# Penalty stage with a carried row and with the choice of experts inside it; ties marked by ScalarE instead of GpSimd

**Profile.** One profiled execution on the slowest core, in us unless ns is written; L12 is line 12 of the kernel. 1 busy time (PEld: TensorE's weight loads), 2 busy tenths in 40 slices (PEclk: granted clock), 3 DMA queues, 4 the chain that ended last, 5 costly groups with the idle time before them and its releaser, 6 DMA issues. The chain is left out here.

```text
span 851.8 us, 15923 instructions; the slowest of 8 cores (844.3 to 851.8 us)
## 1 busy us (share of the span) xinstructions
PE 693.2 (81%) x5756; PEld 448.0 (53%) x5756; DVE 520.1 (61%) x1757; ACT 423.9 (50%) x1001; POOL 88.5 (10%) x80
## 2 busy tenths in 40 slices
PE   4967798757569999999999997678699698859885
PEld 2432232213346666666666665256588556734773
DVE  4548999998985655546565563367863257335542
ACT  1039999985236565656656563042200145334542
POOL 1300000005620000000000000000000034004220
PEclk9976976757589999999999999757655589768885
DMA  3100000000000000000000000020000000021000
GB/s 89 46 26 12 13 26 25 13 0 10 1 1 10 2 11 2 10 5 7 11 1 11 1 2 2 0 82 2 4 3 2 10 21 2 0 81 30 1 1 7
DMA packets 11485, 12.40 MB, mean 15 GB/s; under 512 B 3976, under 2 KB 8848, under 8 KB 11408
## 3 DMA queue, kind: packets, MB, share of 16 engines
q1 hardware_dynamic: 11408, 11.39, 4.8%
HBM read 11.25 MB, written 0.13 MB: 13 GB/s over the span
## 5 line engine op out<-in xcount | busy, mean ns | idle before, releaser
L850 ACT ACTIVATE prob<-prob,nmax 128x256 f32<-128x256 f32 (+7 forms) x128 | 98.8, 772 | 93.7 <-DVE nmax L762 93.6
L284 ACT ACTIVATE yT<-pen,cand 128x1024 bf16<-128x1024 f32 (+1 forms) x124 | 114.2, 924 | 0.6
L762 DVE CUSTOM_DVE_ANT_0 prob<-ps,pen 128x256 f32<-128x256 f32 (+7 forms) x128 | 91.2, 753 | 33.3 <-PE ps L666 32.6
L686 PE MATMUL ps<-ident,prob 128*128 128x128 f32 x576 | 84.3, 286 | 16.9 <-ACT pT L862 16.9
L666 PE MATMUL ps<-kT,qT 64*128 64x512 f32 (+3 forms) x384 | 82.6, 544 | 8.3 <-DVE nmax L762 8.2
L702 PE MATMUL ps<-pT,v 128*64 128x128 f32 x1152 | 78.7, 282 | 12.3 <-DVE pT L774 11.1
L702 PEld LDWEIGHTS ps<-pT,v 128*64 128x64 f32 x1152 | 63.2, 139 | 46.8 <-ACT pT L862 25.0
L686 PEld LDWEIGHTS ps<-ident,prob 128*128 128x128 f32 x576 | 63.0, 143 | 37.6 <-ACT pT L862 22.6
L774 DVE COPY pT<-ps 128x128 f32<-128x128 f32 (+3 forms) x96 | 47.0, 489 | 51.8 <-PE ps L686 51.1
L310 DVE TENSOR_SCALAR_CACHE_REDUCE yT<-pen,cand 128x640 bf16<-128x640 f32 (+2 forms) x93 | 62.5, 697 | 0.4
L862 ACT ACTIVATE pT<-ps 128x512 f32<-128x512 f32 (+2 forms) x96 | 51.6, 537 | 5.9 <-PE ps L686 5.2
(11 more groups left out here) (353 smaller groups left out, 1328.7 us busy)
## 6 DMA issues: line engine op xcount, KB each, us to landing
pack<-in_packs SPq DMA_DIRECT2D x9, 256.0 KB, 2.8
wst<-in_qkv_packs SPq DMA_DIRECT2D x8, 192.0 KB, 2.3
wqkv<-in_wqkv SPq DMA_DIRECT2D x2, 768.0 KB, 6.0
srelu<-in_rope SPq DMA_DIRECT2D x2, 512.0 KB, 3.6
w<-in_w SPq DMA_DIRECT2D x2, 341.0 KB, 3.1
xp<-in_x SPq DMA_DIRECT2D x1, 512.0 KB, 4.2
wprojT<-in_wprojT SPq DMA_DIRECT2D x1, 512.0 KB
wo<-in_wo SPq DMA_DIRECT2D x2, 256.0 KB, 7.3
```

Source lines behind the costliest of these rows:

```text
L284: nc.scalar.activation(m.junk[:, joff(t):joff(t) + P * (t + 1)], m.pen[:, t, 0:P * (t + 1)], ACT.Sign, bias=m.candf[:, i:i + 1], scale=-1. ...
L686: ins = nc.tensor.transpose(m.ps[:, GB[g % 3], (k - k0) * P:(k - k0 + 1) * P], m.prob[:, u % 4, k * P:(k + 1) * P], m.ident[:])
L762: nc.vector.tensor_tensor_reduce(m.prob[:, u % 4, 0:w], m.psf[:, score_bank(t, h) * HALF:score_bank(t, h) * HALF + w], m.pen[:, t, 0:w], 1 ...
L850: nc.scalar.activation(m.prob[:, u % 4, 0:w], m.prob[:, u % 4, 0:w], ACT.Exp, bias=m.nmax[:, u % 4:u % 4 + 1], scale=-1.0, accum_out=m.esu ...
```

**Old kernel.**

| | us |
|---|---|
| time, median of 3 runs | 851.13 (850.22 to 853.02) |
| the profiled execution: its own time | 853.55 |
| the profiled execution: span of its slowest core (core 4) | 851.8 |
| spans of the eight cores | 844.3 to 851.8 |

**Task.**

```python
# attention: penalties from head 0, then the keys of each row are pruned
S = jnp.maximum(att[:, 0], 0.0)
keepS = (i[None, :] != 0) & (i[:, None] != i[None, :])
S = jnp.where(keepS[None], S, 0.0)
S_shifted = jnp.roll(S, 1, axis=-2).at[:, 0, :].set(0.0)
FF = jnp.cumsum(S_shifted, axis=-2)                 # running sum down the rows
att = att - FF[:, None]
FF_mod = jnp.where(causal[None], FF, jnp.inf)
sorted_idx = jnp.argsort(FF_mod, axis=-1)           # stable: among ties the lower key comes first
eff_k = jnp.minimum(memory_budget - 1, i + 1)       # 203 keys, or all of a shorter row
keep = ...                                          # the first eff_k of sorted_idx, and the diagonal
y = jax.nn.softmax(jnp.where(keep, att, -inf), axis=-1) @ v

# experts: which of them, and with what weight
logits = _l2norm(xf) @ _l2norm(gate_w).T
scores = jax.nn.sigmoid(logits)
topk_scores, topk_idx = jax.lax.top_k(scores, 8)
topk_w = topk_scores / jnp.sum(topk_scores, axis=-1, keepdims=True)
```

**Patch.** In the penalty stage the product with ones and GpSimd's running sum are gone. The last row of sums of a tile is carried instead: VectorE adds row 0 of tile t's sums to row 0 of tile t+1's relu (`carry`), the triangle (`before`) now includes the diagonal and a first column of ones, and the queries are stored one place later so that the rows come out shifted. Relu and the copy to `pen` move from VectorE to ScalarE, the mask of the diagonal block to GpSimd; VectorE writes row 0 of `pen` by itself (`first_row`). The choice of experts moves from the experts stage into the turns of this stage; in the experts stage only the turning and copy of the weights is left, and the search begins at once. In the attention stage ScalarE marks ties and sides (Sign, Square, Copy) for two tiles ahead of `keys(0)` and for the other tiles at the ends of its turns; GpSimd has no work there, and VectorE's steps are rewritten, with the first pair's `queries(0)` ahead of the second tile.

```diff
--- before.py
+++ after.py
...
-                nc.gpsimd.memset(m.past[:], 0.0).then_inc(past_ready, 1)
-
-                for t in range(NT - 1):
-                    w = P * (t + 1)
-                    pool.wait_ge(summed, t + 1)
-                    pool.wait_ge(past_ready, t + 1)
-                    nc.gpsimd.tensor_tensor(m.past[:, 0:w], m.past[:, 0:w], m.srelu[:, t % 2, 0:w],
-                                            ALU.add).then_inc(past_ready, 1)
+                nc.gpsimd.memset(m.qs[0:HD0, 0:1], 0.0).then_inc(zeroed, 1)
+                for buf in SROW:
+                    nc.gpsimd.memset(buf, 0.0).then_inc(zeroed, 1)
+                for t in range(NT):
+                    c = slice(0, P - 1) if t == 0 else slice(t * P - 1, t * P + P - 1)
+                    pool.wait_ge(relu_ready, t + 1)
+                    nc.gpsimd.tensor_tensor(SROW[t % 3][:, c], SROW[t % 3][:, c], m.below[:, (t == 0):P],
+                                            ALU.mult).then_inc(masked, 1)
...
+                def logits(t):
+                    nc.tensor.matmul(LOGITS[:, t * E0:(t + 1) * E0], m.xnT[:, t * P:(t + 1) * P],
+                                     m.gateT[:, 0:E0], start=True, stop=True).then_inc(logits_ready, 1)
+
+                pe.wait_ge(zeroed, 1)
+                pe.wait_ge(qk_ready, 4)
                 att(0)
+                att(1)
+                pe.wait_ge(gate_ready, 1)
                 for t in range(NT):
                     w = P * (t + 1)
-                    if t + 1 < NT:
-                        att(t + 1)
-                    pe.wait_ge(relu_ready, t + 1)
-                    pe.wait_ge(past_ready, t + 1)
+                    if t < 4:
+                        logits(2 * t)
+                        logits(2 * t + 1)
+                    pe.wait_ge(masked, t + 1)
+                    if t >= 1:
+                        pe.wait_ge(carried, carried_by(t - 1))
                     if t >= 2:
-                        pe.wait_ge(pen_ready, t - 1)
+                        pe.wait_ge(copied, copied_by(t - 2))
+                        pe.wait_ge(diag_ready, t - 1)
+                    if t == 5:
+                        pe.wait_ge(scored, 1)
                     for a in range(0, w, HALF):
                         b = min(w, a + HALF)
-                        bank = 4 + 2 * (t % 2) + a // HALF
-                        nc.tensor.matmul(m.ps[:, bank, 0:b - a], m.before[:], m.srelu[:, t % 2, a:b],
-                                         start=True, stop=False)
-                        ins = nc.tensor.matmul(m.ps[:, bank, 0:b - a], m.ones[:], m.past[:, a:b],
-                                               start=False, stop=True)
+                        ins = nc.tensor.matmul(m.ps[:, 4 + 2 * (t % 2) + a // HALF, 0:b - a], m.before[:],
+                                               SROW[t % 3][:, a:b], start=True, stop=True)
                     ins.then_inc(summed, 1)
+                    if t + 2 < NT:
+                        att(t + 2)
...
+            @block.scalar
+            def _(act):
+                nc.scalar.activation(m.gate_sq, m.gateT[:], ACT.Square).then_inc(sq_ready, 1)
+                for t in range(NT):
+                    nc.scalar.activation(m.silu[:, t // 4, (t % 4) * P:(t % 4 + 1) * P], m.xn[:, t, :], ACT.Square,
+                                         accum_out=m.rs8[:, t:t + 1]).then_inc(sq_ready, 1)
+                act.wait_ge(sq_ready, NT + 1)
+                nc.scalar.activation(m.rs8[:], m.rs8[:], ACT.Sqrt).then_inc(roots, 1)
+                act.wait_ge(gate_ss, 1)
...
+                def relu(t):
+                    act.wait_ge(att_done, t + 1)
+                    act.wait_ge(zeroed, min(t, 2) + 2)
+                    if t >= 3:
+                        act.wait_ge(summed, t - 2)
+                        act.wait_ge(pen_ready, t - 2)
+                    o = 2 * (t % 2) * HALF
+                    w = P * (t + 1)
+                    nc.scalar.activation(SROW[t % 3][:, 1:w - 1], m.psf[:, o + 1:o + w - 1], ACT.Relu,
+                                         scale=-1.0).then_inc(relu_ready, 1)
+
+                def copy(t):
+                    act.wait_ge(summed, t + 1)
+                    o = pen_bank(t)
+                    if t > 4:
+                        nc.scalar.activation(m.pen[:, t, HALF:t * P], m.psf[:, o + HALF:o + t * P],
+                                             ACT.Copy).then_inc(copied, 1)
+                    if t < 4:
+                        act.wait_ge(diag_ready, t + 1)
+                    elif t + 1 < NT:
+                        act.wait_ge(carried, carried_by(t) - 1)
+                    c = min(HALF, t * P)
+                    nc.scalar.activation(m.pen[:, t, 0:c], m.psf[:, o:o + c], ACT.Copy).then_inc(copied, 1)
+
+                relu(0)
+                relu(1)
+                for t in range(NT):
+                    if t:
+                        copy(t)
+                    if t + 2 < NT:
+                        relu(t + 2)
+                    if t == 3:
+                        act.wait_ge(scored, 1)
+                        nc.scalar.activation(m.score[:, :, 0:E0], m.score[:, :, 0:E0], ACT.Sigmoid).then_inc(scores_ready, 1)
...
+                def carry(t):
+                    o = pen_bank(t - 1)
+                    dve.wait_ge(masked, t + 1)
+                    for a, b in ((1, min(HALF, t * P)), (HALF, t * P)):
+                        if a < b:
+                            if a == HALF:
+                                dve.wait_ge(copied, copied_by(t - 2) + (t > 5))
+                            nc.vector.tensor_tensor(SROW[t % 3][0:1, a:b], m.psf[0:1, o + a:o + b],
+                                                    SROW[t % 3][0:1, a:b], ALU.add).then_inc(carried, 1)
+
+                def diagonal(t):
+                    o = pen_bank(t) + t * P
+                    if t > 4:
+                        dve.wait_ge(copied, copied_by(t) - 1)
+                    nc.vector.tensor_tensor(m.pen[:, t, t * P:(t + 1) * P], m.psf[:, o:o + P], m.later[:],
+                                            ALU.add).then_inc(diag_ready, 1)
+
+                def first_row(t):
+                    dve.wait_ge(diag_ready, t + 1)
+                    if t:
+                        dve.wait_ge(copied, copied_by(t))
+                        dve.wait_ge(carried, carried_by(t - 1))
+                    else:
+                        dve.wait_ge(masked, 1)
+                    nc.vector.tensor_copy(m.pen[0:1, t, 0:t * P + 1], SROW[t % 3][0:1, 0:t * P + 1]).then_inc(pen_ready, 1)
+
                 for t in range(NT):
-                    w = P * (t + 1)
+                    dve.wait_ge(summed, t + 1)
                     if t + 1 < NT:
-                        relu(t + 1)
-                    dve.wait_ge(summed, t + 1)
-                    o = (4 + 2 * (t % 2)) * HALF
+                        carry(t + 1)
+                    diagonal(t)
                     if t:
-                        ch.add(nc.vector.tensor_copy(m.pen[:, t, 0:t * P], m.psf[:, o:o + t * P]))
-                    nc.vector.tensor_tensor(m.pen[:, t, t * P:w], m.psf[:, o + t * P:o + w], m.later[:],
-                                            ALU.add).then_inc(pen_ready, 1)
+                        first_row(t - 1)
+                    if t == 3:
+                        dve.wait_ge(logits_ready, NT)
+                        nc.vector.tensor_tensor(m.score[:, :, 0:E0], LOGITS.rearrange("p (t e) -> p t e", e=E0),
+                                                bcast(m.rs8[:].unsqueeze(2), P, NT, E0), ALU.mult).then_inc(scored, 1)
+                    if t == 4:
+                        dve.wait_ge(scores_ready, 1)
+                        for k in range(NT):
+                            ch.add(nc.vector.max(m.top8[:, k, :], m.score[:, k, 0:E0]))
+                    if t == 5:
+                        ch.hold()
+                        for k in range(NT):
+                            ch.add(nc.vector.match_replace(m.rest[:, k, :], m.top8[:, k, :], m.score[:, k, 0:E0], -1.0))
+                    if t == 6:
+                        ch.hold()
+                        ch.link(nc.vector.scalar_tensor_tensor(out=m.rest[:], in0=m.rest[:], scalar=0.0,
+                                                               in1=m.score[:, :, 0:E0], op0=ALU.is_lt, op1=ALU.mult))
+                        ch.link(nc.vector.tensor_reduce(m.rs8b[:], m.rest[:], AX, ALU.add))
+                        ch.link(nc.vector.reciprocal(m.rs8b[:], m.rs8b[:]))
+                        ch.add(nc.vector.tensor_tensor(m.score[:, :, 0:E0], m.rest[:],
+                                                       bcast(m.rs8b[:].unsqueeze(2), P, NT, E0), ALU.mult))
+                first_row(NT - 1)
...
-        nc.gpsimd.tensor_scalar(same, pen, thr, None, ALU.is_equal).then_inc(self.same_ready, 1)
...
-        nc.gpsimd.tensor_tensor(pen, pen, drop, ALU.add).then_inc(self.dropped, 1)
```

(151 more changed lines are left out.)

47 lines of the change are left out of this document (12 added, 35 removed).

**Effect.** The edit saved 1.4% of the run time.

The changed kernel takes 841.95 us (median; 840.84 to 842.0 in the undisturbed runs) against 850.67 us before; the ratio is 0.9864, interval 0.9818 to 0.9911. It is faster by 8.7 us by these medians and by 11.6 us by the ratio, roughly half of the 20 us that were forecast. 841.95 us lies 2 us beyond the upper end of the range; the ratio, taken from the 851.13 us of before, gives 839.6 us, just inside it.

What follows compares the result with a forecast made beforehand. Stages are separated by barriers, so the three changed stretches all lie on the path and what each loses, the span loses. Gains of 5 + 8.5 + 7, about 20.5 us, gave 830.5 us, range 823 to 840.

Steps and rivals of the forecast that it cites:

- The penalty stage was to win 5 us: Penalty stage: first to last sum about 21 us instead of 28, with 2 us more tail; 5 us gained.
- The choice of experts was to win 8.5 us by moving: Experts stage: ScalarE's search begins at once, spending only 1.2 us on copies of the weights; about 8.5 us gained.
- The first pair of heads was to win 7 us: Attention, first pair: VectorE loses the BIG product and GpSimd's interruptions, ScalarE marks in idle time; about 7 us gained.
- The slower kernel of 858 us: First pair reloads ScalarE's tables every turn and new hand-offs eat the penalty stage's gain: 858 us; slower given 0.03.
- The rest stays: The later pairs and the second layer: stay as they are.

Runs made afterwards that it cites:

- the kernel with the ties alone: The kernel before with only the new handling of ties (marks by ScalarE, no GpSimd), penalties and choice of experts as before; 848.8 and 854.8 us in two executions.

**Why the prediction was right or wrong.**

The main cause of the shortfall: in the penalty stage the granted clock of TensorE fell to half on 4 of 8 cores, at 23 to 24 us, and stayed there for some 20 us. In a second profile of the same work 2 of 8 cores fell. Those cores reach the search 9.6 us after the others (54.2 against 44.6 us on average) and do not make it up, and the slowest core is the time. The prediction took every product of the new stage at full clock, as the trace of before had shown it there until 44 us.

- *The penalty stage was to win 5 us: 21 us in place of 28 from the first sum to the last, and 2 us more of copies after it.* That is the step that failed, and on half of the cores only. With the clock at 1.00 it held and gave more: from the first sum to the last it took 20.3 us on core 1, and the copies after it grew by 0.6 us; the stage ended 7 us sooner than on the slowest core before (43.3 against 50.3 us), on most others more, since some of the old ones had the half clock around the last sum. On a core with the fall the first to the last sum took 30.1 us, against 28 before, so the stage gained nothing and ended 3 us later than on the slowest core before (53.4 against 50.3 us).
- *Why the clock fell.* The product with ones took TensorE real time, and without it the start of the stage holds less of TensorE's work. With every sum issued twice the fall was on 1 of 8 cores. With only the sums of tiles 0 to 2 doubled and the wait ahead of the first scores filled it was on none, the search began at 45.8 to 47.5 us everywhere, and the kernel took 836.6 us in place of 842: work added, time won. Filling the wait alone left the fall on 4 of 8 (one of them for 34 us), and moving the sixteen-column products out of the first turns too (4 of 8, three of them for more than 30 us), so neither of these edits is enough by itself. Nor is the fall new: with the old penalty stage it was on 1 of 16 cores in two traces, with the new one on 6 of 16. The change made it common, and with eight cores of which the slowest counts, common is nearly always. That the work added at the start is what kept the clock up rests on one trace and three times; which part of it counts stays open. The Trainium skill, "TensorE: Matmul & The Clock Gate", section "What's actually happening", says that the window of the activity monitor behind the clock runs freely and that one kernel shows other numbers of slow products from run to run. The two cores that run the same instructions 0.25 us apart until one of them falls agree with it; what the window looks at no run here tells.
- *The choice of experts was to win 8.5 us by moving.* Right on all cores, and 0.6 us better than the forecast: from the stage's start to the first count of the search it took 10.0 us and takes 0.3 to 0.4 us, and the search with what follows up to the first shift of the attention is 0.5 us longer, for the copies of the weights. That is 9.1 us. The operations did fit into the turns: on core 1 they end before the last sum does.
- *The first pair of heads was to win 7 us, with 1 to 2 us of waiting for ScalarE's marks in the first turn and none later.* This term was mis-sized. It won 3.8 us, the same on all cores and in the kernel with the ties alone. The sources were right (the product with BIG, 3.5 us, is gone as a step of its own; the small operation fell from 959 to 157 ns): for the five tiles pruned inside the pair they are 7.9 us less work. But VectorE now waits 1.0, 1.2 and 1.3 us in three turns, and 0.6 us in the first, for ScalarE's marks, together 4.1 us, which leaves 3.8. The turn with the shift of 640 keys shows the sum: 0.63 and 1.68 us less work, 1.29 us of new wait, and 10.5 us became 9.5. The prediction took ScalarE's passes as free after the first turn because it idled. Idle it was, but it stands waiting for VectorE's shift, and the three passes that follow the shift's exponentials (0.9 to 1.1 us each for the wide tiles) end after VectorE's own work on the tile before. An edit meant to start them sooner moved nothing, so this is read from the traces and not shown by a run.
- *Tables.* The slower kernel of 858 us was to come from table loads of ScalarE. The feared reloads for Sign, Square and Exp did not come: in the turns of the first pair there is no table load between them.
- *The rest stays.* From the last tile of the last pair to the end the cores took 316.8 to 325.0 us before and 319.5 to 323.9 us after. What makes these spreads of 8 and 4 us was not looked into.

For the slowest cores, 851.8 us before and 840.2 us after: 6.4 us up to the search, 0.2 us in it, 3.9 us in the attention, 1.1 us after it, together 11.6 us. A core at full clock (829.5 us) had 16.6 us at the start of the search, and 22 us in all, close to the 20 us forecast. That is partly luck: there the penalty stage gave 2 us more than its term, and the first pair 3 us less.

**What to carry to other kernels.**

When work is taken off TensorE in a stretch that TensorE bounds, ask what the granted clock will do, core by core: removed products can cost more by the clock than they save, and with a metric of the slowest core a fall on 6 of 16 cores is a fall in nearly every execution. Look at the spans of all cores before explaining a median; two groups at a fixed distance point at one stretch, and the marks of each core find it. Idle time of an engine is room for new work only if it lies ahead of the point at which the other engine needs the result.

**What the runs showed of the hardware.**

TensorE can be granted half the clock while the profile has it busy without a gap: with TensorE's wait ahead of the first scores filled by two products, core 0 was busy for 4.00 of 4.00 us in two stretches and fell in the second. Once at half clock in this stage, before 30 us, it stayed for 13.7 us or more, and about 20 us on the changed kernel's four cores, with TensorE busy throughout; three cores with the sixteen-column products moved stayed for over 30 us, and one with the wait filled for 34 us.

In the kernel before, VectorE's 128x1 subtraction ended within 0.02 us of GpSimd's add in each of the five tiles in which the two overlapped; in the two others it took 0.28 and 0.16 us. The timeline of the kernel before, first pair:

```profile
218.09 2.91 POOL L402 TENSOR_TENSOR pen<-pen,srelu 128x640 f32<-128x640 f32 x1 [2.96 <-DVE srelu L427]
219.70 1.31 DVE L418 TENSOR_TENSOR need<-count,srelu 128x1 f32<-128x1 f32 x1
```

One ends at 221.00 us and the other at 221.01 us; without GpSimd's work the operation in its place took 157 ns. The add is long too where VectorE's scan runs beside its start: 3.98 us at 896 columns, and 2.38 us at 1024 columns where no scan runs. The Trainium skill, "GPSIMD Engine Reference", section "1. Specifications", has GpSimd's SBUF interfaces as shared with VectorE, with contention for instructions with two inputs in SBUF; the subtraction had two, and the trace agrees.
